# A three-tile transformer layer: token tiles of 111, 121 and 64, the third folded onto both partition halves in the FFN, with new engine orders

**Profiler page.** One profiled execution on the slowest core, in us unless ns is written; L12 is line 12 of the kernel. 1 busy time (PEld: TensorE's weight loads), 2 busy tenths in 40 slices (PEclk: granted clock), 3 DMA queues, 4 the chain that ended last, 5 costly groups with the idle time before them and its releaser, 6 DMA issues.

```text
span 73.0 us, 1174 instructions; the slowest of 8 cores (71.9 to 73.3 us)
## 1 busy us (share of the span) xinstructions
PE 61.3 (84%) x332; PEld 48.6 (67%) x332; DVE 55.7 (76%) x170; ACT 44.3 (61%) x128; POOL 37.4 (51%) x70
## 2 busy tenths in 40 slices
PE   0991199999999689999979957997999999999920
PEld 0990177688569579998958836775786687575500
DVE  0076842669999997999899969999989999896020
ACT  3303995056689889899896754576657556442300
POOL 5100047024993999649908797830249878432000
PEclk9999999999999999999999999999999999999999
DMA  0999999999600000000000000000000000020201
GB/s 2 266 163 196 298 329 289 367 351 331 241 3 0 0 0 9 13 0 0 0 0 0 0 0 0 9 0 0 0 0 0 0 0 0 0 62 4 62 0 42
DMA packets 2406, 5.55 MB, mean 76 GB/s; under 512 B 440, under 2 KB 1120, under 8 KB 2272
## 3 DMA queue, kind: packets, MB, share of 16 engines
q1 hardware_dynamic: 2256, 5.47, 25.1%
q10 hardware_dynamic: 144, 0.01, 0.1%
HBM read 5.18 MB, written 0.30 MB: 75 GB/s over the span
## 4 chain that ended last, share of the span: by engine, by line
PE 51%; DVE 17%; DMA 10%; ACT 8%; POOL 4%; issue 4%; SPq 1%; DVEq 0%
PE bank L1138 14%; PE bank L1168 11%; DMA patch_t<-in_patches 10%; PE bank L1045 7%; PE bank L1084 4%; POOL ln L335 3%; PE bank L1074 3%; PE bank L1150 3%; DVE gu_nat L714 2%; DVE bank L695 2%; PE bank L1072 2%; PE bank L1076 1%; DVE q_abs L722 1%; ACT own_w L477 1%; ACT q_abs L517 1%
## 5 line engine op out<-in xcount | busy, mean ns | idle before, releaser
L1138 PE MATMUL bank<-gu_t,x_dqt 128*111 128x512 f32 (+3 forms) x54 | 12.6, 380 | 1.3 <-ACT x_dqt L533 1.1
L1045 PE MATMUL bank<-w_t,patch_t 128*111 128x256 f32 (+1 forms) x36 | 11.0, 468 | 3.1 <-DMA patch_t<-in_patches 3.1
L1138 PEld LDWEIGHTS bank<-gu_t,x_dqt 128*111 128x111 f32 (+1 forms) x54 | 8.4, 163 | 4.3 <-ACT x_dqt L533 1.5
L1045 PEld LDWEIGHTS bank<-w_t,patch_t 128*111 128x111 f32 (+1 forms) x36 | 7.3, 209 | 5.7 <-DMA patch_t<-in_patches 3.4
L329 POOL TENSOR_TENSOR gu_nat<-gu_nat,q_scale 128x768 f32<-128x768 f32 (+1 forms) x4 | 5.5, 1384 | 8.0 <-DVE gu_nat L323 7.9
L1168 PE MATMUL bank<-dn_t,h_dqt 128*111 128x256 f32 (+3 forms) x36 | 9.2, 386 | 0.0
L695 DVE TENSOR_REDUCE bank<-gu_nat 128x48 f32<-128x768 f32 (+1 forms) x4 | 3.6, 890 | 6.4 <-DMA gu_nat<-in_w_gate_up 6.4
L1030 PE MATMUL bank<-ident 128*128 128x128 f32 x30 | 5.7, 360 | 2.0 <-POOL cst L344 2.0
L1030 PEld LDWEIGHTS bank<-ident 128*128 128x128 f32 x30 | 5.2, 265 | 2.0 <-POOL cst L344 2.0
L1168 PEld LDWEIGHTS bank<-dn_t,h_dqt 128*111 128x111 f32 (+3 forms) x36 | 5.2, 164 | 2.0 <-issue 1.1
L517 ACT ACTIVATE q_abs<-gu_nat 128x768 bf16<-128x768 f32 (+1 forms) x4 | 3.2, 790 | 5.3 <-DVE gu_nat L714 5.3
(11 more groups left out here) (107 smaller groups left out, 155.7 us busy)
## 6 DMA issues: line engine op xcount, KB each, us to landing
gu_nat<-in_w_gate_up SPq DMA_DIRECT2D x3, 384.0 KB, 8.2
att_t<-in_w_mix SPq DMA_DIRECT2D x1, 1024.0 KB, 10.7
w_t<-in_w_embed SPq DMA_DIRECT2D x2, 384.0 KB, 6.6
dn_nat<-in_w_down SPq DMA_DIRECT2D x1, 704.0 KB, 11.6
patch_t<-in_patches SPq DMA_DIRECT2D x2, 333.0 KB, 7.7
gu_nat<-in_w_gate_up SPq DMA_DIRECT2D x1, 256.0 KB, 8.4
patch_t<-in_patches SPq DMA_DIRECT2D x1, 222.0 KB, 8.4
out<-res SPq DMA_DIRECT2D x2, 96.0 KB
```

The source lines that it names most:

```text
L1045: nc.tensor.matmul(ps[0:n, 0:C], patch_t[:, at:at + n], w_t[:, c, :], start=(c == 0), stop=False)
L1138: last = nc.tensor.matmul(ps[0:n, 0:2 * cn], x_dqt[a][:, j, k, 0:n], gu_t[w][:, k, 2 * c0:2 * (c0 + cn)], start=(k == a == w == 0), stop=( ...
```

**Old kernel.**

| | before |
|---|---|
| median of 3 runs | 75.81 us (75.2 to 75.83) |
| profiled execution | 75.1 us; spans of the cores 71.9 to 73.3 us |
| core of the page | span 73.0 us |
| PE busy | 61.3 us (84%) |
| DVE busy | 55.7 us (76%) |
| ACT busy | 44.3 us (61%) |
| POOL busy | 37.4 us (51%) |
| HBM read, written | 5.18 MB, 0.30 MB |
| chain that ended last | PE 51%, DVE 17%, DMA 10%, ACT 8%, POOL 4% |

**Reference program.**

```python
h = concat([cls, patches @ W.T + b]) + pos_enc           # 37 tokens an image, 256 channels
xt = layernorm(layernorm(h)) * ln_w + ln_b
K, V, R = three projections of xt mixed with the token before (R through a sigmoid)
S = scan over tokens: S * decay + K
a = layernorm(h) + ((S * first + K) * V * R) @ Wo.T
h = h + a
x = layernorm(h)
gate = fp4(x) @ fp4(w_gate).T                            # 704 channels
up   = fp4(x) @ fp4(w_up).T
h = h + fp4(silu(gate) * up) @ fp4(w_down).T
```

**Patch.** The tiles hold 111, 121 and 64 tokens. In the FFN the third tile uses all 128 partitions: rows 0 to 63 hold its tokens with the first 352 channels (in another order of chunks), rows 64 to 127 the same tokens with the others. `x_dqt` of that tile is stored between two blocks of zeros, so that a window of 128 columns puts the tokens on either half; gate/up adds both windows into one bank. Its hidden values are two units, of 256 and 96 columns, where there were three. The transposed gate and up lie in natural order, one copy for each part and contraction half, and `DOWN_TURNS` has three turns. The positions come as 74 rows, added by a matmul with a selection matrix made on the core. The order of every engine and the PSUM banks are written anew. The diff, cut to what matters:

```diff
+H_CHUNKS = [(0, 128), (128, 128), (256, 128), (384, 128), (512, 96), (608, 96)]
+IC = len(H_CHUNKS)
...
-FIRST = [j * TI * T for j in range(TILES)]
-COUNT = [min(TI, OWN - j * TI) * T for j in range(TILES)]
-STORES = [[(0, n - n % 16), (n - n % 16, n)] for n in COUNT]
+FIRST = [0, 111, 232]
+COUNT = [111, 121, 64]
+LAST = TILES - 1
+HALF = COUNT[LAST]
+H_ROWS = COUNT[:LAST] + [2 * HALF]
+STORES = [[(r0, r1) for r0, r1 in ((0, n - n % 16), (n - n % 16, n)) if r0 < r1] for n in COUNT]
...
-NPC = len(PIECES)
+LAST_PIECES = [(0, 256), (256, 96)]
+LAST_STARTS = [(0, 256), (512, 608)]
+LAST_CHUNKS = [((0, 1), (2, 3)), ((4,), (5,))]
+TILE_PIECES = [PIECES] * LAST + [LAST_PIECES]
 PC = 2
-NU = 2 * IC - 1
-W_PARTS = [(0, 3), (6, 9), (3, 6), (9, NU)]
-W_SPANS = [[(0, 0, 384, 0)], [(1, 0, 384, 0)], [(0, 384, 320, 0), (1, 640, 64, 320)], [(1, 384, 256, 0)]]
-DOWN_TURNS = [(0, 2), (2, 4), (4, 5), (5, 6)]
+TOKENS_AT = [0] * LAST + [HALF]
+X_WIDTH = 3 * HALF
+NU = 2 * INNER // P
+W_PARTS = [(0, 3), (3, 6), (6, 9), (9, NU)]
+DOWN_TURNS = [(0, 2), (2, 4), (4, 6)]
...
-FUSED = (6, 7, 17)
+FUSED = (6, 7, 16)
...
-A_BANKS, B_BANKS, STAT_BANK = [5, 6, 7], [0, 1, 2, 3], 4
...
+BANK_JOBS = {
+    0: [("em", 0), ("wt", 1, 1), ("wt", 3, 1), ("gu", 0, 2), ("gu", 1, 1), ("ht", 0, 1), ("ht", 2, 0)],
+    1: [("wt", 0, 0), ("v", 1), ("wo", 2), ("dn", 0)],
+    2: [("wt", 0, 1), ("wt", 2, 0), ("xt", 0), ("gu", 0, 1), ("gu", 1, 0), ("gu", 2, 0), ("dn", 1)],
+    3: [("em", 1), ("zt", 1), ("v", 0), ("k", 1), ("wo", 1), ("xt", 2), ("ht", 0, 2), ("ht", 2, 1)],
+    5: [("zt", 0), ("wt", 1, 0), ("wt", 3, 0), ("dt", 2), ("gu", 2, 1), ("ht", 1, 2)],
+    6: [("em", 2), ("k", 0), ("wo", 0), ("xt", 1), ("dt", 0), ("ht", 0, 0), ("ht", 1, 1)],
+    7: [("r", 0), ("zt", 2), ("r", 1), ("wt", 2, 1), ("gu", 0, 0), ("dt", 1), ("gu", 1, 2), ("ht", 1, 0), ("dn", 2)],
+}
...
+    return next((bank, jobs.index(job)) for bank, jobs in BANK_JOBS.items() if job in jobs)
...
-            j, p0, p1 = H_RUNS[u - WU - TILES]
-            c0, c1 = PIECES[p0][0], sum(PIECES[p1 - 1])
-            return hid[0:COUNT[j], j, c0:c1], COUNT[j], (c1 - c0) // BLK
+            j, p = H_UNITS[u - WU - TILES]
+            c0, cn = TILE_PIECES[j][p]
+            return hid[0:H_ROWS[j], j, c0:c0 + cn], H_ROWS[j], cn // BLK
...
-                sp.dma_start(pos[:, :], pos_enc).then_inc(s_par, 16)
-                sp.dma_start(pos_b[:, :], pos_add).then_inc(s_par, 16)
+                sp.dma_start(pos[:, :], positions).then_inc(s_par, 16)
...
-                for j in range(TILES):
+                for j in range(LAST):
                     pad = x_dqt[0][:, j, :, COUNT[j]:COUNT[j] + 1]
                     nc.gpsimd.memset(pad.bitcast(F32), 0.0).then_inc(s_pad, 1)
+                for part in range(2):
+                    sides = x_dqt[part][:, LAST, :, :].rearrange("p k (s t) -> p k s t", t=HALF)[:, :, 0:3:2, :]
+                    nc.gpsimd.memset(sides.bitcast(F32), 0.0).then_inc(s_pad, 1)
                 pool.wait_ge(s_const, CONSTANTS)
-            def positions():
-                pool.wait_ge(s_par, 32)
-                nc.gpsimd.tensor_tensor(pos[:, :], pos[:, :], pos_b[:, :], ALU.add).then_inc(s_pos, 1)
+            def selection():
+                pool.wait_ge(s_const, CONSTANTS)
+                spread = lambda ap: ap.unsqueeze(1).broadcast_to([SELECTED, SELECT_IMAGES, T])
+                nc.gpsimd.tensor_tensor(select[:, :].rearrange("p (i t) -> p i t", t=T),
+                                        spread(ident[0:SELECTED, 0:T]), spread(ident[0:SELECTED, T:2 * T]),
+                                        ALU.add).then_inc(s_select, 1)
...
             constants()
-            dequant(0)
-            positions()
+            back_by_m(0)
+            selection()
             ln1_small(0)
-            round_by_m(1)
+            back_by_m(1)
             ln1_small(1)
+            dequant(1)
             ln1_small(2)
-            dequant(1)
-            back_by_m(2)
-            dequant(2)
+            round_by_m(2)
             round_by_m(3)
             back_by_m(3)
-            dequant(3)
+            round_by_m(4)
             ln3_small(0)
             back_by_m(4)
+            dequant(3)
             ln3_small(1)
+            ln3_small(2)
             back_by_m(5)
-            ln3_small(2)
-            dequant(7)
-            dequant(8)
-            round_by_m(10)
+            dequant(5)
...
+                lo, hi = P * W_PARTS[part][0], P * W_PARTS[part][1]
+                nc.scalar.activation(gu_t[0][:, k, lo:hi], banks[bank][:, 0:hi - lo], ACT.Copy).then_inc(s_wt, 1)
             def weights_rest(part, k):
                 bank, used = bank_of("wt", part, k)
                 act.wait_ge(s_rest, KC * part + k + 1)
-                for dst, src, w in w_copies(part):
-                    ins = nc.scalar.activation(gu_t[1][:, k, dst:dst + w], banks[bank][:, src:src + w], ACT.Copy)
-                ins.then_inc(free[bank], 1)
+                lo, hi = P * W_PARTS[part][0], P * W_PARTS[part][1]
+                nc.scalar.activation(gu_t[1][:, k, lo:hi], banks[bank][:, 0:hi - lo],
+                                     ACT.Copy).then_inc(free[bank], 1)
...
             load_vectors()
+            negative_identity()
             magnitude(0)
-            negative_identity()
             decay_tables()
             first_factors()
             weights_out(0, 0)
             residual(0)
             affine(0)
             own_part(0, 0)
+            own_part(0, 1)
+            scale_weights(2)
             magnitude(2)
-            scale_weights(2)
             norm(1)
             residual(1)
-            own_part(0, 1)
+            receptance(0)
+            affine(1)
+            magnitude(3)
             norm(2)
             residual(2)
-            receptance(0)
-            affine(1)
             affine(2)
...
+            x_norm(0)
+            weights_rest(1, 1)
+            magnitude(5)
+            magnitude(6)
+            weights_rest(1, 0)
+            weights_rest(2, 0)
             weights_out(3, 0)
-            magnitude(6)
-            weights_rest(2, 0)
             weights_out(3, 1)
+            x_norm(1)
+            x_out(0)
             weights_rest(2, 1)
-            weights_rest(3, 1)
-            x_out(0)
-            x_norm(1)
             x_rest(0)
             weights_rest(3, 0)
+            weights_rest(3, 1)
             magnitude(7)
...
-                nc.vector.scalar_tensor_tensor(flat(skv_sb[g]), flat(sk_sb[g]), 0.5, banks[vb][:, 0:KC * WIDTH[g]],
-                                               ALU.mult, ALU.mult).then_inc(free[vb], 1)
+                value = banks[vb][:, 0:KC * WIDTH[g]]
+                nc.vector.scalar_tensor_tensor(value, flat(sk_sb[g]), 0.5, value, ALU.mult, ALU.mult).then_inc(s_kv[g], 1)
             def times_receptance(g):
                 vb, vu = bank_of("v", g)
                 rb, ru = bank_of("r", g)
-                dve.wait_ge(free[vb], vu + 1)
+                dve.wait_ge(s_kv[g], KC + 1)
                 dve.wait_ge(free[rb], ru + 1)
-                nc.vector.scalar_tensor_tensor(flat(rkv[g]), flat(r_sb[g]), 1.0, flat(skv_sb[g]),
-                                               ALU.add, ALU.mult).then_inc(s_kv[g], 1)
+                nc.vector.scalar_tensor_tensor(flat(rkv[g]), flat(r_sb[g]), 1.0, banks[vb][:, 0:KC * WIDTH[g]],
+                                               ALU.add, ALU.mult).then_inc(free[vb], 1)
...
             round_by_m(0)
-            back_by_m(0)
-            others()
+            dequant(0)
...
+            back_by_m(2)
             scan(0)
             sum_and_key(0)
-            scaled(3)
+            block_scale(5)
             times_value(0)
+            times_receptance(0)
+            block_inverse(5)
             mix(1, 0)
+            dequant(2)
             mix(1, 1)
-            magic(3)
-            times_receptance(0)
-            block_scale(5)
-            block_inverse(5)
+            magic(4)
+            mixing_stats(0)
+            scan(1)
+            mixing_mean(0)
+            sum_and_key(1)
+            mixing_variance(0)
+            times_value(1)
+            times_receptance(1)
             scaled(5)
...
-                    pe.wait_ge(s_pos, 1)
-                nc.tensor.matmul(ps[0:n, 0:C], ident[0:n, 0:n], pos[0:n, :], start=False, stop=True).then_inc(done, 1)
+                    pe.wait_ge(s_select, 1)
+                    pe.wait_ge(s_par, 16)
+                at = FIRST[j] % T
+                nc.tensor.matmul(ps[0:n, 0:C], select[:, at:at + n], pos[:, :], start=False, stop=True).then_inc(done, 1)
...
+                n = H_ROWS[j]
+                cn = TILE_PIECES[j][p][1]
                 bank, used = bank_of("xt", j)
                 pe.wait_ge(free[bank], used + 1)
                 if j == 0:
                                 bank, used = bank_of("wt", part, k)
                                 pe.wait_ge(free[bank], used + 1)
```

(159 more changed lines are left out.)

222 lines of the change are left out of this document (100 added, 122 removed), and 5 rows, old and new, of the table B_ORDER.

**Effect.** New time over old: 0.9667, so faster.

The changed kernel takes 72.82 us (median of 4; 72.62 to 73.5) against 75.82 us (median of 4; 75.2 to 79.67): ratio 0.9667, 95% interval 0.9607 to 0.9726, which is 2.5 us (2.1 to 3.0). The profiled execution took 72.85 us; it was 75.1 us before. Some executions run in a slower state, in which one die is slower than the other at a lower clock; the medians and ranges of this document count them, the ratios leave them out.

The account below looks back on a forecast made before the run. Until the first gate/up matmul VectorE and TensorE were taken to bound the kernel together, from there TensorE alone. 75.8 - 2.2 (ahead of gate/up) + 0.4 (FFN) = 74.0 us, range 72.3 to 76.0.

Parts of the forecast that it names:

- TensorE alone sets the end of the FFN, so the fold brings nothing, and the change costs 0.4 us there: FFN: fold takes about 4 us of work from VectorE, ScalarE and GpSimd, but TensorE sets the end; net 0.4 us more.
- Twelve matmuls of 192 columns cost 0.6 us more than six of 384: Third tile's gate/up: six matmuls of 384 become twelve of 192, at 0.16 us against 0.21, 0.6 us more.
- The price of 0.16 us: Cost assumed for each narrow gate/up matmul of 192 columns, taken from rest matmuls (0.94 us for six).
- The fear of doubled cost, 0.32 us: Part of the slower case: narrow float32r matmuls at double cost, 0.32 us; with fillers before ready work, 1.5 us in matmuls.
- Three transposes fewer: FFN on TensorE: three transposes fewer give about 0.4 us back.
- The filler matmuls cost 0.2 us: FFN on TensorE: the filler matmuls between stages may cost 0.2 us.
- 2.2 of the 3.1 us of the front come through to gate/up: Before gate/up: of 3.1 us saved, 2.2 reach its start, including the 1 us wait there; VectorE can follow only partly.
- one pass less: Before gate/up: VectorE gives one weight pass of 0.88 us to GpSimd.
- The ten rest matmuls and twenty copies fewer: Before gate/up: ten rest matmuls fewer save 1.5 us of TensorE at about 0.16 us each; ScalarE makes 20 copies fewer.
- The 182 KB less of loading: Positions shrink by 182 KB, at 325 GB/s 0.55 us before the mixing weights land.
- ScalarE's order: With the new bank order, takes the second tile's z and hu from ahead of the first receptance projection: up to 1.05 us.
- The way to 77.0 us: Strongest slower case: new engine orders give 2 us back in new waits and 1.5 us in matmuls; slower by over 1%: 0.16.

Follow-up runs that it names:

- the front undone: The changed kernel with 182 KB more loaded behind the positions and the scaled receptance weights again behind unit 2's magnitudes and the second tile's norm and residual: 78.33 us, ratio 1.0319.

**Why the forecast of 74.0 us lay in its range although both of its terms were wrong.**

**The main cause.** The gain is not one effect. At the end of the last down matmul it is 1.99 us (69.18 to 67.19, medians of eight cores), in three parts: 0.76 us ahead of gate/up, 0.52 us between gate/up and the down phase, 0.71 us in the down phase. Only the last has an experiment that leaves no rival: the height of the last hidden chunks. In the old kernel alone, 96 and 96 rows in place of 128 and 64 shortened the down phase from 9.75 to 9.00 us and the kernel from 76.08 to 74.84 us (ratio 0.9828, interval 0.9731 to 0.9925); the new kernel's down phase takes 9.05. The fold keeps this gain in the new orders: with the third tile unfolded again the down phase took 10.59 us, and the kernel 74.55 us instead of 72.82. The 0.52 us are TensorE's gaps, 0.66 us between the first gate/up and the first down matmul before and none after; that the new orders closed them is read from the rows.

**The 0.76 us ahead of gate/up** come from the stretch between VectorE's first scan and gate/up: 15.99 us before, 15.22 after, on every core within 0.1 us. Up to the last quantize step of the first tile's tokens VectorE takes 13.43 us before (12.69 busy, core 1) and 12.46 after (12.08 busy): 0.6 us of work less, 0.4 us of idle time less. From there to gate/up it is 0.2 us more. No experiment took the new order of VectorE by itself.

**"TensorE alone sets the end of the FFN, so the fold brings nothing, and the change costs 0.4 us there": wrong.** The FFN up to the last down matmul got 1.2 us shorter (25.70 to 24.47 us, 69.18 - 43.48 and 67.19 - 42.72). The step took a TensorE without gaps from 56 us on as proof that nothing else mattered. It left out two things. First, a gap-free row of matmuls can be stretched: each group of down matmuls with the 64-row chunk took 0.15 to 0.18 us longer than the same group with 96 rows, and 0.75 us in all with the transposes. The old profile hinted at it, in the means of the down matmuls with 128 and 64 rows (core 0):

```profile
L1168 PE MATMUL bank<-dn_t,h_dqt 128*111 128x256 f32 x20 | 5.0, 381 | 0.0
...
L1168 PE MATMUL bank<-dn_t,h_dqt 64*111 64x256 f32 x4 | 1.4, 421 | 0.0
```

The Trainium skill, TensorEngine Tiling (Array Packing), section Tiling Modes, Key Properties, says that changing the tiling mode drains TensorE. That the 64-row chunk is such a change is not shown; the trace agrees in so far as 64 rows among 128 cost time (1.24 against 1.06 us for a group of four). Second, the hidden units arrive just in time. Unfolded, VectorE works 2.6 us more (56.7 against 54.1) and TensorE waits 0.17 and 0.47 us for the last tile's units, which it never does in the folded kernel.

**"Twelve matmuls of 192 columns cost 0.6 us more than six of 384": half of it.** The twelve took 1.56 us and six of 384 took 1.28, 0.3 us more. The price of 0.16 us was taken from rest matmuls of 64 to 192 columns; in the new row one of 192 comes every 0.12 us (the next record starts 1.40 us after the first of the twelve, 56.91 to 58.31 us). The fear of doubled cost, 0.32 us, falls with it.

Three transposes fewer were to give 0.4 us back; a pair takes 0.21 us from start to start, so it is about 0.3.

**"The filler matmuls cost 0.2 us": less, as far as tried.** Without the five of them (unused matmuls) in the FFN the stretch from the first scan to the last down matmul got 0.06 us shorter.

**"2.2 of the 3.1 us of the front come through to gate/up": wrong by 1.4 us, and the step that failed is the path.** The receptance projection does start 2.24 us earlier, but that is lost before VectorE's first scan over the tokens, which starts at 27.50 us in both kernels: projection to scan went from 3.70 to 5.92 us. The new order of TensorE puts `v`, and with it the transposes of the second tile and of the next weight part, ahead of the `k` projection for which the scan waits. VectorE could not have used the 2.24 us either: of the time between 12 us and the scan it was idle for 1.2 to 2.3 us before and is for 0.2 to 1.2 now. The forecast gave VectorE one pass less; the pass that went to GpSimd lay behind the start of gate/up already, and VectorE is busy for 33.3 us ahead of gate/up before and 33.5 after (core 0). The ten rest matmuls and twenty copies fewer shortened engines that did not set this stretch; ScalarE fell from 30.9 to 29.3 us there, and TensorE was given fillers. The early projection is still needed by the new order: with 182 KB more loaded and ScalarE's old order it came 3.3 us later, and gate/up 5.7 us later; on the seven cores whose granted clock fell to 0.50 projection to scan took 7.5 to 8.7 us, and on the one whose clock held 5.9, with gate/up 3.1 us late.

**Where the 2.24 us came from** was misjudged as well. The 182 KB less of loading give 0.4 us (0.38 measured with them put back, 0.55 forecast). ScalarE's order gives about 1.1 us: the second tile's norm and residual (0.91) and a magnitude pass (0.75) no longer stand ahead of the projection, but 0.55 us of mixing does. The forecast put nothing down for the embedding. Its first twelve matmuls took 4.38 to 5.46 us before and 2.75 to 3.07 after, with eleven more fillers ahead of them, and the first tile's transpose starts 0.97 us earlier (medians 18.24 and 17.26 us). These parts are read from the rows and overlap; only the loading was tried alone.

**The sum.** The time lies in the range given, 72.3 to 76.0 us, and that was luck. -2.2 and +0.4 were forecast, -0.8 and -1.2 came, 2.0 us against 1.8: the two errors cancelled. The measured medians differ by 3.0 us and the ratio stands for 2.5; what is above 2.0 lies in the slowest core. Before, core 0 ran the first twelve gate/up matmuls in 4.59 us instead of 3.04, at a granted clock of 0.76 between 43 and 50 us; in the profiled execution after, no core does. How much of the difference this is was not isolated: removing five fillers from the FFN did not bring the low clock back, and in one of the four executions of the new kernel (73.5 us) five cores have a mean granted clock of only 0.945 to 0.954.

**The way to 77.0 us** named a weight pass of VectorE ahead of the second tile's norm on GpSimd. The pass does hold that norm up, 1.10 us for a step that takes 0.29 without it. Moved behind it, gate/up came 0.43 us earlier counted from the scan, but the first down matmul 0.33 us later: the pass costs as much elsewhere.

**What stays open.** How much the fold gives with other orders; the unfolded kernel had one wait of its own making (0.61 us) and 64-row transposes. ScalarE's and VectorE's new orders by themselves. And the eleven fillers ahead of the first embedding, which no run took out.

**What to carry to other kernels.**

A row of matmuls without gaps is not a row at full speed: compare the group times of the same matmuls with different heights; here two chunks of 96 rows were faster than 128 and 64. Before calling an engine the only limit, read how long ahead of their use the inputs arrive; here, with the last unit ready 0.5 us ahead, 2.6 us more of work on VectorE brought TensorE waits. And follow an earlier start to the next engine's first use of it: here 2.24 us won at the projection were gone 6 us later, at the scan, because another job had been put ahead of the one that the scan needs.

**What the runs showed of the hardware.**

- 64-row operands among 128-row ones cost TensorE 0.15 to 0.18 us for each down group that holds one; 96-row ones nothing that can be seen (1.03 us for four records with 96 rows, 1.03 with 128).
- Behind an idle gap of 3.1 us ahead of the first embedding TensorE runs at a lower clock. The old kernel, core 0, and the stretch behind the gap, at a granted clock of 0.57:

```profile
8.90 4.53 PE L1045 MATMUL bank<-w_t,patch_t 128*111 128x256 f32 x12 [3.11 <-DMA patch_t<-in_patches]
```

```profile
8.90:12.00 3.10, 3.10 (x8) 2.31 (x9) 1.81 (x3) 3.07 (x6) 1.18 (x1) 0.57 1.00 312
```

  With fillers ahead of them the same twelve records of the new kernel, core 0, run at 1.00:

```profile
9.14 2.75 PE L1033 MATMUL bank<-w_t,patch_t 128*111 128x256 f32 x12
```

  The clock of the rows does not tell all: on cores 1, 2, 3 and 7 of the old kernel the twelve took 5.19 to 5.46 us with a granted clock of 1.00 shown. The 1.8 us won on core 0 moved the first tile's transpose by 0.22 us there and by 1.45 us on core 1 (18.20 to 16.75).
- The length of an idle gap alone did not decide on the clock: with the front undone it fell on seven cores behind gaps of 2.42 to 3.49 us, and stayed on core 1 behind 2.70 us.
- A GpSimd operation on 121x1 elements takes 1.10 us while VectorE runs a pass of 0.88 us over SBUF, and 0.29 us without it. In the old kernel, where two such passes of VectorE follow each other (core 7, 41.56 to 43.25 us), the same step of the first tile takes 1.61 us, up to 0.04 us behind their end:

```profile
41.68 1.61 POOL L335 TENSOR_TENSOR ln<-ln 111x1 f32<-111x1 f32 x1
```

  The Trainium skill, SBUF — State Buffer, section Terms, calls the ports that VectorE and GpSimd share exclusive for the full instruction, with the loser blocked; the trace agrees (1.10 against 0.29). That it was these ports no run isolates.
